# Attention: the second half of a head's Q projection over seven pairs, and both of its norms behind it

## The diff under test

The 16 matmuls of Q's second half are issued in pairs 9 to 15 (2, 2, 2, 2, 3, 2, 3) instead of 12 to 15 (3, 4, 4, 5). They wait for the evacuation of the first half, no longer for the reduce of its norm. The norm of the first half moves from pair 10 to pair 17, that of the second half from pair 0 to pair 1 of the next head (for head 1, made ahead of the loop, it stays at pair 2 of head 0). Since both squares are now alive at once, the second one gets a buffer of its own, which it shares with the low half of the split row sums; the waits that this needs are added.

```diff
--- before.py
+++ after.py
@@ -184,9 +184,10 @@
         wq_sb = [WC.al(f'wq{i}', [128, NCH * 128], BF16) for i in range(2)]
         q_sb = [WC.al(f'q{i}', [128, TOWN], BF16) for i in range(3)]
         qv_sb = [WC.al(f'qv{i}', [128, 3 * 512], BF16) for i in range(2)]
-        csq = WC.al('csq', [128, 512], BF16)
+        csq0 = WC.al('csq', [128, 512], BF16)
         lhi = WC.al('lhi', [128, 512], BF16)
         llo = WC.al('llo', [128, 512], BF16)
+        csq = [csq0, llo]
         WC2 = Arena(nc, WC.off, SB_GLB, 'wc2')
         p_sb = [WC2.al(f'p{i}', [128, TOWN], BF16) for i in range(NPB - 1)]
         acc_sb = [WC2.al(f'acc{i}', [128, TOWN], F32) for i in range(2)]
@@ -620,7 +621,7 @@
                 if g < 2:
                     wts.append(('ve', q_first[(g, half)]))
                 elif half == 1:
-                    wts.append(('ve', qn_ve[(g, 0)]))
+                    wts.append(('ve', q_ev[(g, 0)]))
                 else:
                     wts.append(('ve', qn_ve[(g - 1, 1)]))
             bank = q_bank.get((g, half), b_q)
@@ -641,21 +642,23 @@
                 lambda e: e.tensor_scalar(q_sb[g % 3][:, sl], q_bank.get((g, half), b_q)[:, 0:512], bq_sb[:, g:g + 1], SCALE,
                                           op0=ALU.add, op1=ALU.mult),
             ], waits=wts, inc='ve')
+
             wts = [('ve', q_ev[(g, half)])]
-            if half == 1:
-                wts.append(('pe', qn_pe[(g, 0)]))
+            if g >= 2 and half == 1:
+                wts += [('pe', qn_pe[(g - 1, 1)])] + ([('pe', comb_rr[(g - 3, 'pe')])] if g >= 3 else [])
             elif g:
-                wts.append(('pe', qn_pe[(g - 1, 1)]))
+                wts.append(('pe', qn_pe[(g - 1, half)]))
             qsq_ve[(g, half)] = P.g('vector', [
-                lambda e: e.tensor_mul(csq, q_sb[g % 3][:, sl], q_sb[g % 3][:, sl]),
+                lambda e: e.tensor_mul(csq[half], q_sb[g % 3][:, sl], q_sb[g % 3][:, sl]),
             ], waits=wts, inc='ve')
 
         def q_norm(g, half):
             bank = q_bank.get((g, half), b_q)
             qn_pe[(g, half)] = P.g('tensor', [
-                lambda e: e.matmul(bank[:, 0:512], onb_sb, csq, start=True, stop=True,
+                lambda e: e.matmul(bank[:, 0:512], onb_sb, csq[half], start=True, stop=True,
                                    skip_group_check=True),
-            ], waits=[('ve', qsq_ve[(g, half)])], inc='pe')
+            ], waits=[('ve', qsq_ve[(g, half)])] + ([('ve', qn_ve[(g, 0)])] if half else [('ve', q_ev[(g, 1)])] if g >= 2 else []),
+                inc='pe')
             qn_ve[(g, half)] = P.g('vector', [
                 lambda e: e.reduce_max(qmx[g % 2][:, half:half + 1], bank[:, 0:512], axis=AXX),
             ], waits=[('pe', qn_pe[(g, half)])], inc='ve')
@@ -837,7 +840,7 @@
                     inc='ve')
             l_free['v'] = P.g('vector', [
                 lambda e: e.tensor_tensor(llo, b_l[:, 0:512], lhi, op=ALU.subtract),
-            ], waits=[('ve', v)], inc='ve')
+            ], waits=[('ve', v), ('pe', qn_pe[(min(h + 2, NH - 1), 1)])], inc='ve')
 
         def combine(h):
             r = ring_slot()
@@ -1140,7 +1143,7 @@
         o_free['V'] = o_free['B'] = l_free['v'] = q_ev[(1, 1)]
 
         QA = {3: (0, 3), 4: (3, 6), 5: (6, 9), 6: (9, 12), 7: (12, 16)}
-        QB = {12: (0, 3), 13: (3, 7), 14: (7, 11), 15: (11, 16)}
+        QB = {9: (0, 2), 10: (2, 4), 11: (4, 6), 12: (6, 8), 13: (8, 11), 14: (11, 13), 15: (13, 16)}
         load_wq(2)
         for h in range(NH):
             for j in range(NPR):
@@ -1158,7 +1161,7 @@
                         q_mm(g, 0, *QA[j])
                     if j in QB:
                         q_mm(g, 1, *QB[j])
-                    if j == 10:
+                    if j == 17:
                         q_norm(g, 0)
                     if j == 7:
                         q_evac(g, 0)
@@ -1166,7 +1169,7 @@
                         q_evac(g, 1)
                 if g + 1 < NH and j == 17:
                     load_wq(g + 1)
-                if h + 1 < NH and j == (0 if h else 2):
+                if h + 1 < NH and j == (1 if h else 2):
                     q_norm(h + 1, 1)
                 if j >= LAG:
                     outputs(h, j - LAG)
```

## What the kernel has to compute

```python
q = (x @ wq + bq).reshape(B, S, HKV, G, D)      # S 4096, D 128, 16 heads
scores = jnp.einsum('bqhgd,bkhd->bhgqk', q, k) * scale
weights = jax.nn.softmax(jnp.where(causal, -1e9, scores), axis=-1)
out = jnp.einsum('bhgqk,bkhd->bqhgd', weights, v)
```

## Where the time went without the edit

| | |
|---|---|
| median of 3 runs | 2394.8 us (2394.18 to 2396.35) |
| profiled execution: its own time, span of its slowest core | 2397.82 us, 2396.3 us |
| spans of the 8 cores | 2388.2 to 2396.3 us |
| busy: TensorE, weight loads, VectorE, ScalarE | 97%, 42%, 34%, 26% |
| chain that ended last, share of TensorE | 90% |
| one attention head, 526 to 553 us: TensorE, ScalarE, VectorE busy | 25.96, 20.77, 16.19 of 27.00 us |
| granted TensorE clock there | 1.00 |
| a 512-column matmul back to back: 388.4 us for 1754 of them | 0.22 us |

### Its profile

One profiled execution on the slowest core, in us unless ns is written; L12 is line 12 of the kernel. 1 busy time (PEld: TensorE's weight loads), 2 busy tenths in 40 slices (PEclk: granted clock), 3 DMA queues, 4 the chain that ended last, 5 costly groups with the idle time before them and its releaser, 6 DMA issues.

```text
span 2396.3 us, 32016 instructions; the slowest of 8 cores (2388.2 to 2396.3 us)
## 1 busy us (share of the span) xinstructions
PE 2319.0 (97%) x11140; PEld 1016.3 (42%) x11364; DVE 824.9 (34%) x1505; ACT 621.6 (26%) x789; POOL 78.6 (3%) x148
## 2 busy tenths in 40 slices
PE   5899999999999999999999999999999999999999
PEld 2344433333333443444444444444444444444444
DVE  2432245566554335323333332111333333333101
ACT  1444437777776332111111110000111111110000
POOL 2000000000000000000000000000000000000000
PEclk9999999999999999999999999999999999999999
DMA  9624111111355830522443237776223442234872
GB/s 160 104 36 71 18 27 19 19 19 27 66 84 107 193 112 1 100 52 51 84 84 61 45 57 140 163 165 148 50 53 65 84 79 47 48 74 85 184 158 89
DMA packets 57285, 193.46 MB, mean 81 GB/s; under 512 B 10246, under 2 KB 14854, under 8 KB 48940
## 3 DMA queue, kind: packets, MB, share of 16 engines
q0 software_dynamic: 23808, 139.99, 34.1%
q1 hardware_dynamic: 33324, 51.40, 6.7%
HBM read 306.18 MB, written 25.18 MB: 138 GB/s over the span
## 4 chain that ended last, share of the span: by engine, by line
PE 90%; DMA 3%; issue 2%; ACT 2%; DVE 1%; another core or an unknown queue 1%; POOL 0%; DVEq 0%; ACTq 0%; SPq 0%; POOLq 0%
PE pq L1275 32%; PE pq L1437 15%; PE pq L900 5%; PE pq L729 5%; PE pq L453 4%; PE pq L414 4%; PE pq L628 4%; PE pq L1302 4%; PE pq L1287 4%; PE pq L1353 4%; PE pq L781 4%; DMA wkv_wv<-wv_h 2%; PE pq L799 2%; DMA out_d<-dx_stg 1%; ACT wc_p L742 1%
## 5 line engine op out<-in xcount | busy, mean ns | idle before, releaser
L1275 PE MATMUL pq<-dv_xln,dw_wsl 128*128 128x512 bf16 x3513 | 804.7, 379 | 4.3 <-ACT ds_s L1320 0.3
L1275 PEld LDWEIGHTS pq<-dv_xln,dw_wsl 128*128 128x128 bf16 x3584 | 350.2, 98 | 424.5 <-issue 3.7
L1437 PE MATMUL pq<-dx_x2s,dw_wsl 128*128 128x512 bf16 x1754 | 388.4, 379 | 5.6 <-DVE dx_stg L1455 2.2
L1320 ACT ACTIVATE ds_s<-pq 128x512 bf16<-128x512 f32 x112 | 66.9, 597 | 939.1 <-PE pq L1302 884.3
L1337 DVE TENSOR_TENSOR ds_x<-ds_s,pq 128x512 bf16<-128x512 bf16 x108 | 74.3, 688 | 650.6 <-PE pq L1302 614.8
L742 ACT ACTIVATE wc_p<-pq,gl_nb 128x1024 bf16<-128x1024 f32 (+4 forms) x252 | 256.2, 1046 | 71.9 <-PE pq L729 65.6
L1437 PEld LDWEIGHTS pq<-dx_x2s,dw_wsl 128*128 128x128 bf16 x1792 | 174.7, 98 | 216.8 <-issue 7.2
L1455 DVE TENSOR_TENSOR dx_stg<-pq,dx_stg 128x512 f32<-128x512 f32 x64 | 42.0, 688 | 334.6 <-PE pq L1437 141.9
L781 PE MATMUL pq<-wc_p,pp_V 128*128 128x512 bf16 (+3 forms) x493 | 139.6, 363 | 1.1 <-DVE pl_p L753 0.2
L1287 PE MATMUL pq<-dp_c,dw_wsl 128*128 128x512 bf16 x438 | 131.1, 379 | 2.2 <-DVE dp_d L1098 1.7
L1302 PE MATMUL pq<-dp_d,dw_wsl 128*128 128x512 bf16 x440 | 131.3, 379 | 1.6 <-DVE xg_x L1328 1.0
(11 more groups left out here) (183 smaller groups left out, 1750.6 us busy)
## 6 DMA issues: line engine op xcount, KB each, us to landing
dw_wsl<-w_h POOLq DMA_DIRECT2D x56, 1216.0 KB, 10.0
dw_wsl<-w2b_h POOLq DMA_DIRECT2D x16, 960.0 KB, 10.8
dw_wsl<-w2a_h POOLq DMA_DIRECT2D x16, 896.0 KB, 9.6
wa_xr<-x_tiles POOLq DMA_DIRECT2D x6, 2048.0 KB, 40.2
wc_wq<-wq_h POOLq DMA_DIRECT2D x16, 512.0 KB, 5.7
dw_ev<-xo_oc SPq DMA_DIRECT2D x32, 256.0 KB, 6.1
wo_w<-wo_h POOLq DMA_DIRECT2D x16, 512.0 KB, 14.8
xres_d<-dw_ev SPq DMA_DIRECT2D x32, 256.0 KB, 6.1
```

Of the source, the lines that this page charges most:

```text
L1275: ms = [(lambda hc, bank=bank, wo_=wo_: (lambda e: e.matmul(bank[:, 0:TD], w[:, wo_ + hc * 128: wo_ + (hc + 1) * 128], xln2[tt][:, hc * TD ...
L1437: ms.append((lambda j=j, t=t: (lambda e: e.matmul(banks[t][:, 0:TD], w[:, j * 128:(j + 1) * 128], x2s[:, j * 2 * TD + t * TD: j * 2 * TD + ...
```

## Timing with the edit

About level: a run takes 0.34% less time than it did.

The changed kernel takes 2387.6 us where the kernel before takes 2395.8 us in the same measurement (medians); the ratio is 0.9966, with a 95% interval of 0.9955 to 0.9976. It is faster by about 8.2 us.

The account below looks back on a forecast made before the run. TensorE was taken to bound the attention (25.96 us of a head's 27 us), losing short waits for the Exp. Over fourteen heads: 2394.8 - 9.4 + 1.8 = 2387.2 us; predicted 2387.5 us, range 2383 to 2393 us.

Parts of the forecast that it names:

- The first wait: Before the scores of pair 10: 0.57 us lost in the mean, of which two Q matmuls fill about 0.45 us a head.
- The norm at pair 17: Before the scores of pair 0: about 0.38 us lost, half of it filled by the norm (0.22 us).
- The charge for the late reduce: Second norm's reduce queues on VectorE behind pair 1's mask, delaying the next Q matmuls: 0.13 us a head, 1.8 us in all.
- The orders called safe: Evacuation before the norm, and low half of the row sums against the shared buffer: over 0.5 us of room.
- Passing on the gain: The stages behind the attention are bound by TensorE and pass the gain on.
- The slower end: Late reduce delays pair 3's Q matmuls, row-sum split and combine over 0.8 us a head: about 2401 us; slower has chance 0.07.

## Afterwards

### Why the prediction was right

**The main cause.** In a head TensorE lost about 0.44 or 0.72 us, in turn, ahead of the scores of pair 10, waiting for the Exp of pair 8, because nothing but scores and outputs stood in pair 9. (A head is 18 pairs of key tiles; the scores of a pair reuse the bank that the Exp of two pairs earlier empties.) The change puts two Q matmuls there. The scores of pair 10 start 0.14 us behind the end of that Exp in both kernels, and as long after those of pair 9 as before (1.30 and 1.58 us), so 0.43 us of work a head cost nothing: 14 x 0.43 = 6.0 of the 8.2 us gained. With these two matmuls alone moved on to pair 10 the kernel took 2392.1 us, 5.0 us more than the changed kernel, with heads 0.43 us longer; with them in pair 9 and nothing in pairs 10 and 11 it took 2388.1 us.

**The first wait.** The prediction took it as 0.57 us in the mean, of which the two matmuls fill 0.45. Two matmuls of 0.22 us can't fill more than the 0.43 that they take, and 0.43 is what was measured. What they don't fill is left in every other head, where the Exp of pair 8 comes 0.28 us later. In those heads the two matmuls themselves start 0.20 us late, behind the evacuation of the first half (it ends at 469.94 us, they start at 470.08); that costs nothing while the Exp ends later still (470.89).

**The norm at pair 17.** The prediction said that a norm (0.22 us) would fill half of a wait of 0.38 us ahead of the scores of pair 0. The interval from pair 17 to pair 0 stayed 1.25 us with the norm in it, so it holds to the hundredth; 0.17 us of the wait are left. With the norms moved and Q's second half left in its old pairs, the heads were 0.15 us shorter than before (0.22 less 0.06), and the kernel took 2394.0 us against 2395.8.

**The charge for the late reduce.** This step was wrong in its cause. The prediction charged 0.13 us a head, because the reduce of the second norm would queue behind the mask of pair 1 and hold up the Q matmuls of pair 3. In twelve of the thirteen heads 1 to 13 it ended 0.33 or 0.34 us ahead of those matmuls and was in time; in head 7 it cost 0.13 us. What the change did cost is 0.06 us a head at another place, an order that the prediction called safe because its condition is met over 0.5 us early: the second square shares a buffer with the low half of the row sums, and the subtraction that makes that half got a second wait, though what it waits for was long done. It starts 0.06 to 0.07 us later, and the combine hangs on it: the combine's first matmul follows its end by 0.15 us in either kernel. With a buffer of its own for the square, and so a single wait, this went back from 2.06 to 2.00 us per head. The Trainium skill, in "Perfetto Trace Analysis", section "Identifying Dependency Chains", says that an instruction that waits on several engines may get separate semaphore instructions put ahead of it for the further conditions. The trace agrees: ahead of the subtraction VectorE's queue has two entries for conditions in the changed kernel, 0.07 us apart, and one with the separate buffer.

**The orders called safe.** The prediction gave over 0.5 us of room to the first norm behind the evacuation of the second half, and to the shared buffer. The room was there: the evacuation ended at 507.12 us and the norm came at 507.69. It did not name a third order, that the second norm has to wait for the first one's reduce. That holds at no cost only with a pair between the two norms (the reduce ends at 509.71 us, the norm comes at 510.13): with the second at pair 0 TensorE waited 0.97 us a head for the reduce, and the kernel took 2401.1 us, slower than the changed kernel by 14 us.

**Passing on the gain.** From the last Exp to the end it took 1649.7 us before and 1649.5 us after; nothing was given back.

**The sum.** Predicted 0.45 + 0.22 - 0.13 = 0.54 us a head, measured 0.43 + 0.22 - 0.06 = 0.59, over 14 heads. The predicted gain was 7.6 us (7.3 with the rounding to 2387.5), the measured one 8.2. That the forecast of 2387.5 us lies 0.1 us from the 2387.6 measured is luck: it counted from 2394.8 us for the kernel before, which took 2395.8 in the comparison, and this made up for the gain that it had too small.

**The slower end.** The prediction put 2401 us on a late reduce that costs over 0.8 us a head, 11 us against 9 gained. These terms give 2397 us; for more the gain at pair 10 has to be lost too. Neither came about.

### What to carry to other kernels

Where two engines hand work to each other over a ring of buffers, look at the interval between two handovers rather than at the average load: filler work is free up to the length of the wait in exactly that interval, and here it was worth nothing one slot later. When filler is moved, follow what it frees and what it shares: a result in the same bank needs its reader out of the way first, and a shared buffer adds a wait that can cost even when it has long been met, if the instruction is what others wait for (here 0.06 us).

### What the runs showed of the hardware

- A second wait that has long been met delayed a VectorE instruction by 0.06 to 0.07 us (0.80 to 0.86 us from the start of the cast). On TensorE it was 0.11 us: the scores of pair 10, with one condition, start 0.14 us behind the end of the Exp that holds them up, those of pair 0, which also ask for a Q evacuated long before, 0.25 us behind it, in both kernels. No run took that second condition away, so on TensorE it is a reading of the trace alone.
- A recorded gap on TensorE understated the loss by 0.16 us: a 512-column matmul is recorded with 0.38 us, but the next starts 0.22 us after it. A gap of 0.81 us cost 0.97 us a head. The Trainium skill, in "TensorE: Matmul & The Clock Gate", section "Step-by-step: what each phase is for", has the drain of one matmul overlap the next and gives about 216 ns from start to start for 512 columns; the trace agrees, with 0.22 us.
- Every other head has 0.28 us more between pairs 9 and 10, in all seven kernels, because the Exp of pair 8 starts that much later behind the small activations for the bound. In two successive heads of the changed kernel (ScalarE, then the next head's):

```profile
469.17 0.20 ACT L683 ACTIVATE gl_qmx<-gl_qmx 128x1 f32<-128x1 f32 x1
469.78 3.12 ACT L745 ACTIVATE wc_p<-pq,gl_nb 128x1024 bf16<-128x1024 f32 x3 [0.40 <-PE pq L732]
...
495.31 0.20 ACT L683 ACTIVATE gl_qmx<-gl_qmx 128x1 f32<-128x1 f32 x1
495.63 3.13 ACT L745 ACTIVATE wc_p<-pq,gl_nb 128x1024 bf16<-128x1024 f32 x3
```

The Exp follows 0.41 us behind the small activation in one and 0.12 us in the other. It has two conditions, the scores and row sums that had ended 2 us before, and the view names the scores as what it waited for; but they report their end just as early in both heads, 0.61 us after they began. Nearly the whole difference lies between the queue's entries for the two conditions, which are 0.33 us apart in one head and 0.06 us in the other. Why it alternates is open; it wasn't tried.
